# Two-layer transformer on eight cores: half of layer 0's looked-up weights decoded by TensorE from comparison planes

## The chip, the cores and the metric

One Trainium2 chip, all 8 cores. Each core computes 2 of the 16 images (sequences) and shares nothing with the others. The metric is the device time in microseconds (us) of the slowest core. Before the change it is 221.24 us, the median of three runs (220.41 to 221.31).

## The reference

The input is x of shape 16 x 256 x 256 (images, tokens, features). Each of two layers normalises its input and adds two branches to it:

- Layer 0: causal attention with 16 heads (W_qkv, W_proj), and a gated feed-forward network, `down(silu(gate(xn)) * up(xn))`, 688 wide, whose three weight matrices are looked up: `w = lut[idx]` with a table of 16 fp32 values and integer indices 0 to 15.
- Layer 1: causal attention with rotary embedding, and a mixture of 8 experts of width 176 (the two largest of 8 routing weights count), plus a shared expert of width 352.

Output: x after layer 1, in fp32.

## The kernel before

Every product is made to nearly fp32 precision: each operand is split into a rounded part `hi` and a rest `lo` (both in a 32-bit rounded type), and three products, hi*hi, hi*lo and lo*hi, are summed (`three`, lines 563 to 567). So each weight must be stored twice, hi and lo.

**Layer 0's weights.** Gate and up go into tile wA (2784 columns of 128 rows), down into wC (1536 columns). The indices arrive as 16-bit numbers and are decoded in four chunks of 1024, 1024, 1024 and 1248 columns (0: gate/up of tiles 0 and 1; 1: down of tiles 0 to 3; 2: gate/up of tiles 2 and 3; 3: all the rest). For each chunk DVE isolates the four bits of the index (BIT, line 871), ACT makes eight candidate planes, each one of a pair of neighbouring table values, chosen by bit 0 (VALUE, line 776: `lut + lutd * bit0`), and DVE folds the eight into one by seven predicated copies (SELECT, line 879). Then ACT rounds the result (WHI, line 781) and POOL subtracts to get the rest (WLO, line 1046).

**The work.** Images are r = 0, 1 in layer 0 and r = 2, 3 (the same two) in layer 1. Steps are named KIND:r:j. LNS and LNN normalise, X transposes, QK and V project, STK rearranges q and k by DMA (four groups of six DMAs), MAX and NM find the row maxima of the scores (MXM and STM add the mask), ST makes the scores, ACT their exponentials, PV multiplies with v, TR and OT transpose the outcome, PROJ projects it. G:r:j is gate and up of FFN tile j (12 products; 6 for the narrow last tile of layer 0), H splits its result into hi and lo, D:r:j is down (6 products, summed in `acc`). YP, YF and YA add sums to x. LOAD brings weights, HI and LO split them. WARM is eight products of zeros that keep TensorE active and go nowhere.

**What sets the order.** Five lists in `ORDERS` (lines 107 to 173), one for each engine and one for the DMA queue of SP, hold the steps; each engine works its list off strictly in order, and each step begins with waits on semaphores. Attention's products share two PSUM buffers, `pair[0]` and `pair[1]`, taken in turn by the steps of `UNIT_KINDS` in PE's order (`banks_free`, `read_out`): a step can start when the reader of the step two places before it is done. QK of image 1 is one of these, so the scores after it wait for DVE's reading of QK:1 (line 891). The weights of gu1_0 lie where the indices and candidate planes lie, so LOAD:gu1_0 waits for all chunks (lines 508 to 510), and the loads of layer 1 queue behind it on SP.

Of the kernel before, what the change touches and what calls it, by code (L numbers as in the profile page):

```python
# [65 lines left out]
DN_COL, GU_HALF = N_GU0, 2 * GU_TILE  # L66
CHUNKS = ((("A", 0, GU_HALF),), (("C", 0, 4 * D),), (("A", GU_HALF, GU_HALF),),
          (("A", 2 * GU_HALF, N_GU0 - 2 * GU_HALF), ("C", 4 * D, 2 * D)))
WIDTH = [sum(w for _, _, w in parts) for parts in CHUNKS]
IDX_AT = [sum(WIDTH[:c]) for c in range(len(CHUNKS))]  # L70
N_CHUNKS = len(CHUNKS)
CHUNK_OF_G, CHUNK_OF_D = (0, 0, 2, 2, 3, 3), (1, 1, 1, 1, 3, 3)
CHUNK_MAX = max(WIDTH)
# [7 lines left out]
PIECES = [("qkv0", "act", "dve"), ("wo0", "act", "dve"), ("qkv1", "act", "dve"),  # L81
# [1089 lines left out]
```

## Time and profile before

| | us |
|---|---|
| median of three runs | 221.24 |
| the profiled execution's own time | 220.72 |
| its span (first to last instruction, slowest core) | 219.0 |
| PE busy | 190.7 |
| DVE busy | 162.3 |
| ACT busy | 131.6 |
| POOL busy | 96.7 |
| SELECT (predicated copies on DVE, 28) | 38.3 |
| VALUE (on ACT, 32) | 39.1 |

How to read it: the profile is of one execution, and its engine times are sums over the whole span. Instructions of an engine overlap at their ends, so the time that one costs in a row of the same kind is read from start to start. An engine may be full in one stretch and idle in the next; the stretches of the span count, not the sums.

### The profile page before, as it was taken

Reading aid. Unit: us, or ns where it says so; the run is one execution under the profiler, and the core shown is the slowest. Engines: PE = TensorE matmul, PEld = TensorE weight load, DVE = VectorE, ACT = ScalarE, POOL = GpSimd, SP = SyncE. Lnnn points to the kernel's source line nnn. Section 1 sums busy time; section 2 is a strip of 40 time slices with the busy share of each in tenths; the row PEclk is TensorE's granted clock in tenths of the full one; section 3 lists DMA queues with packets and bytes.
Section 4 is the critical chain, followed back from the end, with each engine's and each line's share of the span. In section 5 each row is a group of like instructions: output and inputs, shape, how many; then the busy total and the mean of one; then the engine's idle time right before and its main releaser. Section 6 shows DMA issues by size and latency. Waiting matters only on the chain.

```text
span 219.0 us, 4589 instructions; the slowest of 8 cores (216.5 to 219.0 us)
## 1 busy us (share of the span) xinstructions
PE 190.7 (87%) x1706; PEld 163.3 (75%) x1706; DVE 162.3 (74%) x314; ACT 131.6 (60%) x224; POOL 96.7 (44%) x97
## 2 busy tenths in 40 slices
PE   0356298998999998998988998989999999999993
PEld 0355296684588987788977967878878988889993
DVE  1389999999699996647599483997696874345772
ACT  0699795987899758764866432437533546364320
POOL 5104004400243447164964995777781133273320
PEclk9988559998899999999999999999999999999999
DMA  3870356103657200697722577001653023000011
GB/s 97 223 250 0 58 97 104 33 4 49 107 89 164 82 18 2 190 250 288 197 91 41 93 201 154 0 1 28 106 101 63 0 72 128 0 0 3 0 48 51
DMA packets 10277, 19.07 MB, mean 87 GB/s; under 512 B 2560, under 2 KB 3984, under 8 KB 10000
## 3 DMA queue, kind: packets, MB, share of 16 engines
q1 hardware_dynamic: 10176, 18.68, 35.6%
q8 instruction: 14, 0.23, 0.4%
q0 software_dynamic: 80, 0.10, 0.2%
q14 instruction: 7, 0.06, 0.1%
HBM read 11.87 MB, written 0.54 MB: 57 GB/s over the span
## 4 chain that ended last, share of the span: by engine, by line
PE 52%; DVE 18%; SPq 3%; issue 3%; DMA 2%; ACT 2%; DVEq 0%
PE gu L565 5%; PE gu L566 5%; PE gu L567 5%; DVE values L879 4%; PE acc L565 4%; PE pv L681 4%; SPq L502 3%; PE acc L567 3%; PE acc L566 3%; PE pairb L655 3%; PE paira L655 2%; DVE mx L984 2%; PE pairb L565 2%; DVE mx L983 2%; DMA stk<-split 2%
## 5 line engine op out<-in xcount | busy, mean ns | idle before, releaser
L879 DVE COPY_PREDICATED values<-bits,values 128x1024 f32<-128x1024 uint16 (+1 forms) x28 | 38.3, 1393 | 3.0 <-ACT values L776 2.5
L565 PE MATMUL gu<-xT,wG 128*128 128x256 f32 x112 | 32.7, 292 | 0.0
L566 PE MATMUL gu<-xT,wG 128*128 128x256 f32 x112 | 31.5, 282 | 0.0
L567 PE MATMUL gu<-xT,wG 128*128 128x256 f32 x112 | 31.5, 281 | 0.0
L846 ACT ACTIVATE th<-gu 128x256 f32<-128x256 f32 (+1 forms) x40 | 15.3, 384 | 24.1 <-PE gu L567 23.9
L1059 POOL TENSOR_TENSOR hs<-hb,hs 128x256 fp32r<-128x256 f32 (+1 forms) x18 | 17.5, 979 | 26.6 <-ACT hs L855 26.5
L1089 POOL TENSOR_TENSOR hb<-hb,combB 128x256 f32<-128x256 f32 x22 | 17.8, 810 | 20.5 <-DVE hb L1022 19.1
L1015 DVE SCALAR_TENSOR_TENSOR th<-th,gu 128x256 f32<-128x256 f32 (+1 forms) x40 | 16.5, 413 | 12.6 <-ACT th L846 12.4
L855 ACT CAST hs<-hb 128x256 fp32r<-128x256 f32 (+1 forms) x40 | 16.0, 404 | 13.2 <-POOL hb L1089 9.0
L565 PEld LDWEIGHTS gu<-xT,wG 128*128 128x128 f32 x112 | 21.1, 188 | 1.0 <-DVE hb L1022 0.5
L566 PEld LDWEIGHTS gu<-xT,wG 128*128 128x128 f32 x112 | 21.2, 189 | 0.0
L567 PEld LDWEIGHTS gu<-xT,wG 128*128 128x128 f32 x112 | 21.1, 188 | 0.0
L776 ACT ACTIVATE values<-bit0b,lut,lutd 128x1024 f32<-128x1024 uint16 (+1 forms) x16 | 20.4, 1331 | 0.0
L776 ACT ACTIVATE values<-bits,lut,lutd 128x1024 f32<-128x1024 uint16 x16 | 18.7, 1233 | 2.6 <-POOL wA L1046 2.5
L1027 DVE TENSOR_TENSOR hs<-hb,hs 128x256 fp32r<-128x256 f32 x22 | 13.6, 625 | 8.5 <-ACT hs L855 8.4
L1046 POOL TENSOR_TENSOR wA<-values,wA 128x1024 fp32r<-128x1024 f32 (+1 forms) x3 | 6.5, 2163 | 28.6 <-ACT wA L781 27.7
L1053 POOL TENSOR_TENSOR wG<-rawG,wG 128x1024 fp32r<-128x1024 f32 x7 | 16.8, 2417 | 4.0 <-ACT wG L766 4.0
L1022 DVE SCALAR_TENSOR_TENSOR hb<-th,gu 128x256 f32<-128x256 f32 (+1 forms) x40 | 16.8, 421 | 2.4 <-POOL hs L1059 1.0
L565 PE MATMUL acc<-wA,hs 128*128 128x256 f32 x56 | 17.0, 303 | 0.3 <-DVE hs L1027 0.3
L828 ACT ACTIVATE prob<-pairb 128x768 f32<-128x768 f32 x17 | 13.8, 812 | 4.6 <-PE pairb L664 2.9
L711 PE MATMUL paira<-ident,xn 128*128 128x128 f32 x12 | 2.8, 379 | 15.2 <-DVE xn L937 15.2
L566 PE MATMUL acc<-wA,hs 128*128 128x256 f32 x56 | 15.6, 279 | 0.0
(199 smaller groups left out, 576.4 us busy)
## 6 DMA issues: line engine op xcount, KB each, us to landing
stk<-split SPq DMA_DIRECT2D x96, 64.0 KB, 2.3
rawG<-w_lin SPq DMA_DIRECT2D x7, 512.0 KB, 9.5
rawA<-w_lin SPq DMA_DIRECT2D x8, 256.0 KB, 4.5
combB<-comb_kept SPq DMA_DIRECT2D x2, 1024.0 KB, 6.2
rawQ<-w_lin SPq DMA_DIRECT2D x1, 776.0 KB, 5.7
idx<-idx SPq DMA_DIRECT2D x3, 256.0 KB, 7.1
rawB<-w_lin SPq DMA_DIRECT2D x1, 768.0 KB, 9.2
xt<-x_in SPq DMA_DIRECT2D x2, 256.0 KB, 5.6
```

What stands on the lines that cost most here:

```text
L565: pe.matmul(out, lhs(0), rhs(0), start=start, stop=False, **more)
L566: pe.matmul(out, lhs(0), rhs(1), start=False, stop=False, **more)
L567: return pe.matmul(out, lhs(1), rhs(0), start=False, stop=stop, **more)
L776: act.activation(value_of(r, j), bit_of(r, 0), ACT.Identity, scale=lutd[:, j:j + 1], bias=lut[:, 2 * j:2 * j + 1]).then_inc(value_done, 1)
L846: act.activation(th[rows, g % 2, :], gu[g % 2][rows, 0, :], ACT.Tanh, scale=0.5).then_inc(tanh_done, 1)
L855: act.copy(hs[rows, g % 3, 0, :], hb[rows, g % 2, :]).then_inc(h_hi, 1)
L879: dve.copy_predicated(value_of(r, kept), bit_of(r, bit), value_of(r, other)).then_inc(select_done, 1)
L1015: dve.scalar_tensor_tensor(th[rows, g % 2, :], th[rows, g % 2, :], 1.0, gu[g % 2][rows, 0, :], ALU.add, ALU.mult)\
L1022: dve.scalar_tensor_tensor(hb[rows, g % 2, :], th[rows, g % 2, :], 0.5, up_of(g, r, j), ALU.mult, ALU.mult).then_inc(hid_done, 1)
L1053: pool.tensor_tensor(piece(r, 1), raw_piece(r), piece(r, 0).bitcast(F32), ALU.subtract)\
L1059: pool.tensor_tensor(hs[rows, g % 3, 1, :], hb[rows, g % 2, :], hs[rows, g % 3, 0, :].bitcast(F32), ALU.subtract).then_inc(h_lo["pool"], 1)
L1089: pool.tensor_tensor(hb[:, g % 2, :], hb[:, g % 2, :], combB[:, j - TS, :], ALU.mult).then_inc(weighted, 1)
```

## The change

- Chunks 0 and 1 are now gate/up of tiles 0 to 3 (1024 columns each) and are decoded as before. Everything else (2272 columns: down of all tiles, gate/up of tiles 4 and 5) comes in five units, `DECODED`, four of 512 columns and one of 224.
- For a unit the indices of 32 rows are repeated on four groups of 32 partitions, for each quarter of the 128 rows: 128 partitions x 4 x 512 16-bit numbers, loaded by SP (QUAD). ACT subtracts the number of the partition group, 0 to 3 (SHIFT), and writes bf16. DVE compares with 0, 4, 8 and 12 (PLANE, four per unit), so a plane holds 1 where the index is 4v plus the group's number. PE multiplies each plane with a diagonal 128x32 table that holds the table values, as the sum of three bf16 pieces (DC: 4 planes x 3 pieces x 4 quarters = 48 matmuls of 512 columns; each quarter writes its own 32 PSUM partitions). ACT rounds the PSUM result (DC on ACT), DVE subtracts to get the rest (DC on DVE). TABLE on DVE builds the diagonal table once.
- DC takes its turn in the two PSUM buffers (`UNIT_KINDS`).
- qkv0 is loaded and split in two pieces, qk0 and v0. SP's first loads are now steps of its list, led by the indices; x of image 0 is the fifth DMA.
- LOAD:gu1_0 also waits for the last DC. LOAD:qkv1 waits for the last plane, as the repeated indices lie where qkv1 goes.
- All five orders are written anew, those of layer 1 too. WARM appears seven times ahead of layer 1 and four times at its start (before: ten and once).

The core of the diff:

```diff
-CHUNKS = ((("A", 0, GU_HALF),), (("C", 0, 4 * D),), (("A", GU_HALF, GU_HALF),),
-          (("A", 2 * GU_HALF, N_GU0 - 2 * GU_HALF), ("C", 4 * D, 2 * D)))
+CHUNKS = (("A", 0, 2 * GU_TILE), ("A", 2 * GU_TILE, 2 * GU_TILE))
+QUADS = LUT // 4
+PIECES_OF_VALUE = 3
+DECODED = (("C", 0, 2 * D), ("C", 2 * D, 2 * D), ("A", 4 * GU_TILE, GU_TILE),
+           ("A", 5 * GU_TILE, N_GU0 - 5 * GU_TILE), ("C", 4 * D, 2 * D))
 "sp":
+        IDX:0 LUT TABLE XL:0 QUAD:0 XL:1 IDENT LOAD:qk0 QUAD:1 IDX:1 LOAD:v0 MASKS LOAD:wo0 QUAD:2 QUAD:3 STK:0:0
+        QUAD:4 STK:0:1 STK:0:2 STK:0:3 NM:0:0 LOAD:qkv1 ROPE NM:0:1 STK:1:0 LOAD:gu1_0 STK:1:1 LOAD:gu1_5 STK:1:2
...
 "pe":
+        X:0 DC:0 QK:0 DC:1 WARM:2 X:1 WARM:5 DC:2 WARM:7 MAX:0:0 MXM:0:0 MAX:0:1 WARM:13 MXM:0:1 WARM:0 V:0 DC:3
+        WARM:4 MAX:0:2 WARM:10 MXM:0:2 MAX:0:3 MXM:0:3 MAX:0:4 MXM:0:4 NM:0:0 G:0:0 MAX:0:5 MXM:0:5 DC:4 MAX:0:6
+        MXM:0:6 D:0:0 MAX:0:7 MXM:0:7 ST:0:0 STM:0:0 ST:0:1 STM:0:1 NM:0:1 ST:0:2 STM:0:2 QK:1 G:0:1 ST:0:3 STM:0:3
+        PV:0:0 ST:0:4 ST:0:5 PV:0:1 STM:0:4 STM:0:5 G:0:2 G:0:3 PV:0:2 ST:0:6 MAX:1:0 STM:0:6 MXM:1:0 G:1:0 ST:0:7
...
 "act":
+        VALUE:0:0 VALUE:0:1 VALUE:0:2 SHIFT:0 VALUE:0:3 VALUE:0:4 X:0 HI:qk0 VALUE:0:5 SHIFT:1 HI:v0 DC:0 VALUE:0:6
+        VALUE:0:7 QK:0 SHIFT:2 DC:1 X:1 SHIFT:3 DC:2 VALUE:1:0 VALUE:1:1 V:0 VALUE:1:2 DC:3 WHI:0 SHIFT:4 VALUE:1:3
+        NM:0:0 VALUE:1:4 G:0:0 VALUE:1:5 H:0:0 VALUE:1:6 DC:4 VALUE:1:7 ST:0:0 ST:0:1 NM:0:1 ST:0:2 HI:qkv1 QK:1
...
 "dve":
+        BIT:0:0 BIT:0:1 DIFF TABLE LNS:0 BIT:0:2 BIT:0:3 SELECT:0:0 LNS:1 LNN:0 PLANE:0:0 PLANE:0:1 PLANE:0:2
+        PLANE:0:3 SELECT:0:1 X:0 LNN:1 LO:qk0 SELECT:0:2 PLANE:1:0 LO:v0 DC:0 PLANE:1:1 PLANE:1:2 PLANE:1:3 QK:0
+        SELECT:0:3 PLANE:2:0 DC:1 PLANE:2:1 BIT:1:0 PLANE:2:2 PLANE:2:3 SELECT:0:4 X:1 DC:2 PLANE:3:0 PLANE:3:1
+        MAX:0:0 SELECT:0:5 MAX:0:1 PLANE:3:2 PLANE:3:3 SELECT:0:6 BIT:1:1 DC:3 SELECT:1:0 MAX:0:2 MAX:0:3 MAX:0:4
+        PLANE:4:0 BIT:1:2 PLANE:4:1 PLANE:4:2 G:0:0 PLANE:4:3 MAX:0:5 SELECT:1:1 DC:4 MAX:0:6 MAX:0:7 SELECT:1:2
+        SELECT:1:3 SELECT:1:4 BIT:1:3 SELECT:1:5 SELECT:1:6 QK:1 G:0:1 G:0:2 LO:qkv1 MAX:1:0 G:0:3 G:1:0 MAX:1:1
...
 # SP: gu1_0 and qkv1 wait for the decode
+                        unit_filled(sp, ("DC", N_DECODED - 1, None))
+                elif name == "qkv1":
+                    sp.wait_ge(plane_done, QUADS * N_DECODED)
+                elif kind == "QUAD":
+                    if r >= 2:
+                        shift_done(sp, r - 2)
...
 # PE
+                elif kind == "DC":
+                    banks_free(pe, s)
+                    if r == 0:
+                        pe.wait_ge(table_step, 2 * PIECES_OF_VALUE)
+                    width = DECODED[r][2]
+                    for v in range(QUADS):
+                        pe.wait_ge(plane_done, QUADS * r + v + 1)
+                        for n in range(PIECES_OF_VALUE):
+                            for g in range(4):
+                                mm = pe.matmul(banks(s)[32 * g:32 * g + 32, 0, 0:width], table[:, n, v, :],
+                                               plane[:, v, g, 0:width], start=v == n == 0,
+                                               stop=v == QUADS - 1 and n == PIECES_OF_VALUE - 1, skip_group_check=True)
+                        if v < QUADS - 1:
+                            mm.then_inc(plane_read, 1)
+                    mm.then_inc(unit_ready, 1)
...
 # ACT
+                elif kind == "SHIFT":
+                    act.wait_ge(quad_loaded[r], 16)
+                    act.wait_ge(quad_table_loaded, 32)
+                    wait(act, plane_done, QUADS * r)
+                    act.activation(quads_of(offset, r), quads_of(quads[:, r % 2, :], r), ACT.Identity,
+                                   bias=quad[:, QUADS:QUADS + 1]).then_inc(shifted["act"], 1)
+                elif kind == "DC":
+                    unit_filled(act, s)
+                    act.copy(decoded_w(r, 0), banks(s)[:, 0, 0:DECODED[r][2]]).then_inc(decoded_hi, 1)
...
 # DVE
+                elif kind == "PLANE":
+                    shift_done(dve, r)
+                    if r and j == QUADS - 1:
+                        unit_filled(dve, ("DC", r - 1, None))
+                    elif r:
+                        dve.wait_ge(plane_read, (QUADS - 1) * (r - 1) + j + 1)
+                    dve.tensor_scalar(plane[:, j, :, 0:DECODED[r][2]], quads_of(offset, r), 4.0 * j, None, ALU.is_equal)\
+                        .then_inc(plane_done, 1)
+                elif kind == "DC":
+                    dve.wait_ge(decoded_hi, r + 1)
+                    dve.tensor_tensor(decoded_w(r, 1), banks(s)[:, 0, 0:DECODED[r][2]], decoded_w(r, 0).bitcast(F32),
+                                      ALU.subtract).then_inc(read_out(s), 1)
```

## Rows read from the trace of the kernel before

**Rows 1.** Spans of the cores: the slowest, with its mean granted clock.

```profile
core 7: 219.0 us, clock 0.961
```

**Rows 2.** The page's 40 slices: busy tenths of PE and DVE, granted PE clock.

```profile
PE   0356298998999998998988998989999999999993
...
DVE  1389999999699996647599483997696874345772
...
PEclk9988559998899999999999999999999999999999
```

**Rows 3.** Stretches: length; busy us of PE, PEld, DVE, ACT, POOL; clock; DMA.

```profile
0.00:57.50 57.50, 37.64 (x296) 29.64 (x296) 47.96 (x72) 41.84 (x44) 11.34 (x14) 0.85 0.41 92
57.50:102.10 44.60, 43.31 (x429) 36.19 (x426) 35.20 (x60) 33.95 (x57) 22.05 (x18) 1.00 0.52 133
102.10:140.00 37.90, 34.68 (x276) 30.90 (x274) 26.43 (x67) 19.51 (x42) 28.87 (x23) 1.00 0.49 120
140.00:210.00 70.00, 69.40 (x666) 61.12 (x667) 48.69 (x109) 35.07 (x81) 32.99 (x41) 1.00 0.18 39
```

**Rows 4.** Chain of waits, 8 to 60 us: start, us, what.

```profile
48.27 1.24 DVE split L891
```

**Rows 5.** DVE in time order, 0 to 90 us: start, us, line, operation.

```profile
11.32 1.32 DVE L879 COPY_PREDICATED values<-bits,values 128x1024 f32<-128x1024 uint16 x1 [2.47 <-ACT values L776]
12.53 0.69 DVE L942 TENSOR_TENSOR xT<-paira,xT 128x512 fp32r<-128x512 f32 x1
13.45 1.76 DVE L887 TENSOR_TENSOR wB<-rawB,wB 128x1536 fp32r<-128x1536 f32 x1 [0.23 <-ACT wB L766]
15.12 0.42 DVE L871 TENSOR_SCALAR bits<-idx 128x1024 uint16<-128x1024 uint16 x1
15.46 0.42 DVE L871 TENSOR_SCALAR bit0b<-idx 128x1024 uint16<-128x1024 uint16 x1
...
30.31 3.72 DVE L879 COPY_PREDICATED values<-bits,values 128x1024 f32<-128x1024 uint16 x3
...
56.71 0.41 DVE L1015 SCALAR_TENSOR_TENSOR th<-th,gu 128x256 f32<-128x256 f32 x1
```

**Rows 6.** Groups by line and shape, 0 to 80 us: busy us, mean ns.

```profile
L776 ACT ACTIVATE values<-bits,lut,lutd 128x1024 f32<-128x1024 uint16 x16 | 18.7, 1233 | 2.6 <-POOL wA L1046 2.5
...
L871 DVE TENSOR_SCALAR bits<-idx 128x1248 uint16<-128x1248 uint16 x3 | 1.4, 493 | 0.1
```

**Rows 7.** DMA issues: operation, count, size, median us to landing.

```profile
lut<-lut_in SPq DMA_DIRECT2D x1, 8.0 KB, 5.2
```

**Rows 8.** PE in time order: start, us, line, operation.

```profile
17.20 0.41 PE L567 MATMUL pairb<-xT,wB 128*128 128x256 f32 x1
17.41 0.41 PE L565 MATMUL pairb<-xT,wB 128*128 128x256 f32 x1
...
46.79 0.28 PE L566 MATMUL pairb<-xT,wB 128*128 128x256 f32 x1
46.90 0.28 PE L567 MATMUL pairb<-xT,wB 128*128 128x256 f32 x1
...
77.77 0.51 PE L655 MATMUL pairb<-stk 49*128 49x256 f32 x4
...
78.98 0.39 PE L565 MATMUL gu<-xT,wA 128*128 128x256 f32 x1
...
197.67 0.64 PE L681 MATMUL pv<-prob,vaug 128*32 128x256 f32 x8
198.13 0.40 PE L684 MATMUL pv<-prob,vaug 128*32 128x128 f32 x8
198.46 0.39 PE L565 MATMUL acc<-wA,hs 128*128 128x256 f32 x1
```

**Rows 9.** PE's weight loads in time order: start, us, line, operation.

```profile
56.73 0.16 PEld L681 LDWEIGHTS pv<-prob,vaug 128*32 128x32 f32 x8 [0.21 <-issue]
```

**Rows 10.** SP's queue in time order: start, us, line, operation.

```profile
22.92 15.91 SPq L502 DMA_DIRECT2D stk<-split x24
```

More of the change, by code:

```diff
@@ L80 @@
 N_GPIECE, N_DPIECE = NF[1] // 2, NF[1] // 2
-PIECES = [("qkv0", "act", "dve"), ("wo0", "act", "dve"), ("qkv1", "act", "dve"),
+PIECES = [("qk0", "act", "dve"), ("v0", "act", "dve"), ("wo0", "act", "dve"), ("qkv1", "act", "dve"),
           ("wo1", "act", "pool")] \
@@ L149 @@
+        G:3:13 H:3:13
     """,
     "dve": """
-        LNS:0 DIFF BIT:0:0 BIT:0:1 BIT:0:2 LNN:0 SELECT:0:0 X:0 LO:qkv0 BIT:0:3 BIT:1:0 SELECT:0:1 LNS:1 SELECT:0:2
-        SELECT:0:3 SELECT:0:4 QK:0 SELECT:0:5 SELECT:0:6 LNN:1 BIT:1:1 BIT:1:2 SELECT:1:0 BIT:1:3 SELECT:1:1 X:1
-        BIT:2:0 SELECT:1:2 SELECT:1:3 SELECT:1:4 MAX:0:0 MAX:0:1 MAX:0:2 SELECT:1:5 MAX:0:3 SELECT:1:6 MAX:0:4
-        MAX:0:5 MAX:0:6 MAX:0:7 BIT:2:1 SELECT:2:0 SELECT:2:1 SELECT:2:2 QK:1 BIT:2:2 SELECT:2:3 SELECT:2:4 BIT:2:3
@@ L155 @@
-        BIT:3:0 SELECT:2:5 SELECT:2:6 BIT:3:1 BIT:3:2 G:0:0 MAX:1:0 G:0:1 BIT:3:3 MAX:1:1 SELECT:3:0 MAX:1:2 MAX:1:3
-        G:0:2 G:0:3 MAX:1:4 SELECT:3:1 MAX:1:5 SELECT:3:2 MAX:1:6 SELECT:3:3 G:1:0 MAX:1:7 SELECT:3:4 G:1:1
-        SELECT:3:5 SELECT:3:6 TR:0 YP:0 G:1:2 OT:0 G:1:3 G:0:4 LO:qkv1 LO:wo0 G:0:5 YP:1 YA:0 YF:0 LNS:2 TR:1 LNN:2
-        OT:1 G:1:4 X:2 G:1:5 QK:2 ROT:2 G:2:0 YF:1 YA:1 G:2:1 LNS:3 ROTLO:2 LT:2 LNN:3 G:2:2 X:3 G:2:3 CT:2 MAX:2:0
-        MAX:2:1 G:2:4 MAX:2:2 MAX:2:3 H:2:3 G:2:5 H:2:4 G:2:6 QK:3 MAX:2:4 H:2:5 ROT:3 MAX:2:5 G:2:7 MAX:2:6 H:2:6
@@ new lines @@
+        G:1:1 MAX:1:2 LO:wo0 MAX:1:3 TR:0 G:1:2 MAX:1:4 MAX:1:5 YP:0 MAX:1:6 G:1:3 MAX:1:7 OT:0 G:0:4 YA:0 YP:1
+        G:0:5 YF:0 LNS:2 TR:1 LNN:2 OT:1 G:1:4 X:2 G:1:5 QK:2 ROT:2 G:2:0 YF:1 YA:1 G:2:1 LNS:3 ROTLO:2 LT:2 G:2:2
+        LNN:3 CT:2 G:2:3 X:3 G:2:4 MAX:2:0 MAX:2:1 MAX:2:2 MAX:2:3 H:2:3 G:2:5 H:2:4 G:2:6 QK:3 H:2:5 H:2:6 ROT:3
+        MAX:2:4 G:2:7 G:2:8 MAX:2:5 ROTLO:3 MAX:2:6 H:2:7 MAX:2:7 G:2:9 H:2:8 G:2:10 H:2:9 G:2:11 MAX:3:0 MAX:3:1
+        MAX:3:2 H:2:10 G:2:12 MAX:3:3 H:2:11 G:2:13 MAX:3:4 H:2:12 G:3:0 MAX:3:5 H:2:13 G:3:1 G:3:2 LT:3 G:3:3 CT:3
@@ L579, in _ @@
                     unit_read(pe, ("X", r, None))
-                    piece_ready(pe, ("qkv0", "qkv1")[r // B])
+                    piece_ready(pe, ("qk0", "qkv1")[r // B])
                     for qk in range(2):
@@ L591, in _ @@
                     unit_read(pe, ("X", r, None))
-                    piece_ready(pe, ("qkv0", "qkv1")[r // B])
+                    piece_ready(pe, ("v0", "qkv1")[r // B])
                     wide = D + NE if kind == "VR" else D
```

262 lines of the change are left out of this document (152 added, 110 removed).

## The prediction

> **What bounds the kernel now.** First the cores: 216.5 to 219.0 us, the slowest is core 7 [rows 1]. That is the profiled execution's span; its own time is 220.72, so 1.7 us lie around the span, and it stands 0.5 under the median of the runs, 221.24. I sum against 220.7.
>
> Then the slices of the page: DVE reads 8 or 9 from the third slice to the fifteenth but for one, PE from the sixth on, with a hole just ahead and a granted clock of 0.5 beside it [rows 2]. The stretches make that exact. Up to 57.5 us PE is busy for 37.6 us, and part of that is the filler WARM. From 57.5 (where PV:0:1 ends on PE) to 102.1 (OT:1) it is busy 43.3 of 44.6, to 140 for 34.7 of 37.9, then 69.4 of 70 [rows 3]. So PE sets the end, and its work has one late start: what matters is how much of PE's real work is behind it when it becomes full, and when that is. The chain of waits says what it waits for before that: QK:1's split on DVE, from 48.27 [rows 4], which lets go of the bank that the scores of image 0 need. DVE reaches it through its own list, full of decoding.
>
> **DVE up to QK:1.** From the two written orders, DVE's steps ahead of and with QK:1 differ so (prices are start to start, from [rows 5]):
> - BIT: ten before, eight after, at 0.34 (15.12 to 15.46): -0.7.
> - SELECT: 17 before (chunks 0 and 1 and three of chunk 2), 14 after (all of both chunks), at 1.2 (3.72 for three, less the overlap): -3.6.
> - PLANE: 20 new, sixteen of 128x2048 and four of 128x896, a tensor-scalar compare in 16 bits. The nearest row is BIT, the same instruction class with 16 bits in and out: 0.42 for 1024 columns, 0.49 for 1248 [rows 5, 6], so 0.26 to 0.33 ns a column; 2048 columns make 0.69 to 0.76, less 0.08 of overlap. I take 0.62 and 0.30: 16x0.62 + 4x0.30 = +11.1. Upper end: at one element per step like the 32-bit subtraction at 13.45 (1.76 for 1536, so 1.1 ns a column) a plane costs 2.3, and all of them 42. Lower end: BIT's own 0.34, +6.8, as if width were free. I take the middle because class and width type are BIT's.
> - DC subtraction out of PSUM: five, four with 512 columns; the X row has that shape, 0.69, so 0.62 start to start: +2.8.
> - TABLE: five tiny instructions, each with a wait on the one before, and one of 384 elements. No row shows it; between 0.8 (six overlapped small ones) and 3: +1.8.
> - LO:qk0 and LO:v0 in place of LO:qkv0 (1.76 for 1536 columns): one fixed part more, +0.1. G:0:0 (two instructions of 0.41) now comes ahead of QK:1: +0.8.
>
> Sum +12.3. LNS, LNN, X, QK and MAX are the same on both sides. In exchange the wait of 2.47 us for ACT's values at 11.3 [rows 5] goes, since LNS:1 and the table lie there now; but TABLE waits for two loads behind the indices and the table of values, and the nearest landing, that of the values, took 5.2 us from its issue [rows 7]; so of the 2.5 I count 2.2 as won. QK:1 ends on DVE at 49.5 + 12.3 - 2.2 = 59.6 instead of 49.5. The decode is then complete, while before, at these prices, 17 us of it are still to come. ACT is no bound there: 16 VALUE at 1.2 [rows 6], five SHIFT of at most 2.5 (two VALUEs' width) and casts make some 42 us. SHIFT runs ahead of its planes in ACT's order, with X, HI:qk0 and QK:0 queued behind it; that costs X:0 and QK:0 some 3 us each, which is inside the DVE sum, since DVE is full then.
>
> **PE up to there.** A DC unit is 48 matmuls into four groups of 32 columns. The nearest row is PV, which writes the same four groups: eight records of 256 columns in fp32 take 0.46 us (197.67 to 198.13) [rows 8]. Nearest by moving cost are the 256 columns of a 32-bit-rounded product, 0.118 a piece [rows 8]; taken one after another 48 of double width would cost 48x0.22 = 10.6, four at a time 2.65. PV taken singly by that price is at least 0.94, so the groups do run side by side. I take 2.7 and for all (4.4 units' width) 12 us. Before 59 us PE has room for it: the span's first 57.5 hold 20 us of idle time [rows 3] and 80 of the 88 filler products. So DC costs PE nothing on the path; without that cover it would cost 12.
>
> A rule speaks against it. PV loads weights of 32 columns ahead of each record, yet all eight of the first kind lie within 0.16 us [rows 9]. The Trainium skill says (TensorEngine Tiling (Array Packing), Restrictions and Gotchas) that column tiling excludes Fast Weight Load. If each of a DC unit's 48 loads then took 0.11 us and stood in line, a unit would take 5.3 us, not 2.7, and all units 23; the row shows loads of this shape overlapped, at 0.02 a piece, so I stay with 2.7.
>
> **From there on.** Before at 57.5, PE has done ST:0:0 to 0:5, PV:0:0, PV:0:1, G:0:0, G:0:1, QK:1. After at 59.6 it has the same without ST:0:4, ST:0:5 and PV:0:1 (2x0.6, from 77.77 to 78.98 for two with masks, and 0.8) and with D:0:0 (six at 0.118 = 0.7) [rows 8]. So it stands 1.3 us of work further back and 2.1 us later: +3.4. What follows to OT:1 is the same set of steps in both orders. Of the 44.6 us, 1.3 are visible idle time [rows 3], and since DVE has nothing of the table left, I count them as gone: +2.1. STK:1 starts at 59.6 and issues for 16 us as STK:0 does [rows 10], with four loads put between: MAX:1:6 gets its rows near 80. PE's list up to it holds 25 us of work from 59.6, so nothing is gained or lost there. The new LOAD:qkv1 ahead of NM:0:1 waits for the last plane, near 47, and NM:0:1 comes after 52, so it blocks nothing. Layer 1 has the same steps; its new order I price at zero, between -3.2 (all idle time from 102.1 to 140 [rows 3]) and +3. POOL loses two WLO, which nothing waits for any more. Forecast: 220.7 + 2.1 = **222.8**, slightly slower.
>
> **Rivals.**
> 1. *The stretch after 57.5 closes up (faster).* PE's work from 57.5 to 102.1, priced piece by piece: 186 products at 0.118 = 21.9; ten ST and eight MAX with masks at 0.6 = 10.8; six PV at 0.8 = 4.8; TR, OT, NM, two each, some 3.9: 41.4 of 44.6, so 3.2 us are gaps. If the whole of these goes, and with gu1's loads possible from about 62 instead of 87 the conversions leave POOL's and ACT's list ahead of layer 1 and its 3.2 us of idle time go too, the result is 220.7 + 3.4 - 3.2 - 3.2 = 217.7. It decides if the gaps are DVE's and POOL's, and not switches of shape on PE or the chain through ROT and LNS:3. For it: POOL is busy 28.9 of 37.9 us from 102 to 140 [rows 3]. Against: PE hardly waits there.
> 2. *QK:1 comes later still.* Between MAX:0:5 and ST:0:2 PE has little to do and the clock can fall to its lower level: in the hole before 26 us it did, 0.5 granted [rows 2], and products went from 0.118 to 0.21 [rows 8]. QK:1's 24 would cost 5.1 instead of 2.8; with a late LOAD:qkv1, whose HI stands ahead of QK:1 on ACT, 2 more: 225 to 227. The Trainium skill (TensorE: Matmul & The Clock Gate, HAM oscillation) tells the same of bursts with idle time between them; by it 225, by the full work that I count from 53 us on, 222.8.
> 3. *The change doesn't do what it says*: planes at half of BIT's rate add 0.53x16 + 0.25x4 = 9.5, so 232; DC groups one after another would add 8x4.4 = 35 to PE, of which some 14 have room, 243.
>
> **How the numbers follow.** Forecast 0.45 (its own range 220.5 to 225), rival 1 0.31 (214 to 220), rival 2 0.13, rival 3 0.11. A measurement here tells about 0.5% from no change: 220.1 to 222.3. Faster: nearly all of rival 1 and a little of the forecast, 0.33. Same: 0.21, most from the forecast. Slower: 0.46. The range leaves out half of rival 3, and the tail of rival 1: 215 to 232.
>
> **What would show it.** Right: DVE's QK:1 split ends near 60 us; a plane takes about 0.7 us; a DC unit's last step, after its last plane, is short and PE's time per unit at full clock about 2.7; PE is nearly full from 60 on; OT:1's transposes near 104. Wrong: QK:1 ends by 56 or after 63; planes above 1 us; PE idle from 60 to 100; or a layer 1 (from OT:1 to the end, 117 us before) that is shorter by more than 2 us, which is rival 1.

## The result: 225.1 us, slower by 1.6 per cent

The changed kernel takes 225.13 us (median of four runs, 223.78 to 226.37), the kernel before 221.28 in the same runs: ratio 1.016, 95% interval 1.012 to 1.020. The forecast was 222.8, slightly slower. Its side held, and so did its terms for DVE, for DC and for PE's work; the size is 2.3 us too low, as the start of the full stretch was put too early, more idle time was counted as gone than went, and one wait was not in the sum. Runs that were disturbed for reasons outside the kernel are left out of every comparison here.

The changed kernel's profiled execution took 223.78 us. Its cores: span and granted clock, then the page's 40 slices ([rows 1, 2] are those of before).

```profile
core 3: 221.9 us, clock 1.000
...
core 4: 219.8 us, clock 1.000
...
core 7: 219.8 us, clock 0.999
```

```profile
PE   0059989898999999898999899999999999999993
...
DVE  1789999999747573335678966988563885426653
...
PEclk9999999999999999999999999999999999999999
```

The hole in PE's row is gone, and so is the lowered clock of the first third: 1.0 in the mean on nearly all cores, where it was 0.96 to 0.98 over the span. DVE is at 9 from the fourth slice to the tenth. The stretches of the slowest core, core 3, cut at the same points of the program as [rows 3] (length; busy us of PE, PEld, DVE, ACT, POOL; clock; DMA):

```profile
0.00:59.70 59.70, 42.77 (x492) 28.09 (x492) 52.38 (x91) 43.86 (x46) 14.02 (x15) 1.00 0.48 123
59.70:104.00 44.30, 42.58 (x432) 34.94 (x429) 22.41 (x47) 26.61 (x51) 22.41 (x18) 1.00 0.58 152
104.00:140.00 36.00, 34.63 (x294) 31.94 (x292) 27.28 (x68) 14.44 (x34) 20.86 (x20) 1.00 0.39 87
140.00:212.00 72.00, 71.63 (x688) 62.94 (x686) 46.42 (x112) 35.75 (x82) 33.12 (x42) 1.00 0.18 43
```

PE's idle time after 59.7 us is 1.7, 1.4 and 0.4 us: PE still sets the end. DVE in time order shows the first unit's four planes and QK:1's split; PE in time order shows the second DC unit (at 22.86).

```profile
13.41 2.49 DVE L952 TENSOR_SCALAR plane<-offset 128x2048 bf16<-128x2048 bf16 x4
...
57.91 1.22 DVE L983 TENSOR_TENSOR split<-paira,split 128x1024 fp32r<-128x1024 f32 x1
```

```profile
22.86 2.77 PE L626 MATMUL pairb<-plane,table 128*32 128x512 bf16 x48
```

To see where the time went, three instants on every core of the profiled executions, the median of eight each: the start of QK:1's split on DVE, the start of QK:2's rope step on DVE (the first of layer 1 that waits for everything of layer 0), and the end.

| kernel | QK:1 | QK:2 | end | time, ratio [95%] |
|---|---|---|---|---|
| before | 48.3 | 107.5 | 217.9 | 221.3 |
| changed | 57.3 | 110.7 | 221.0 | 225.1, 1.016 [1.012, 1.020] |
| cast later (e1) | 57.1 | 109.9 | 220.2 | 224.5, 1.012 [1.007, 1.018] |
| one piece (e2) | 61.6 | 115.8 | 226.5 | 229.4, 1.035 [1.029, 1.040] |
| one piece and fillers (f4) | 59.3 | 112.8 | 223.2 | 227.8, 1.027 [1.021, 1.033] |
| narrow planes (e3) | 55.7 | 109.4 | 219.3 | 222.9, 1.006 [1.002, 1.009] |

QK:1 comes 9.0 us later and QK:2 only 3.2; layer 1 from there takes 110.3 us instead of 110.4. So on the median core the whole loss is there at QK:2, and the cores fall into two groups: on 1, 2, 4 and 7 QK:2's step starts at 109.2 to 110.1 (2.0 later than before in the median), on the other four at 111.2 to 112.1.

### The profile page after: what moved, and what is told of

Same layout as the page of the kernel before. It is cut to its first block, busy times and chain, and to the rows that moved or that the text cites. A ratio compares the mean times of both kernels' runs of the same rounds, so it can differ in the third digit from the quotient of the medians.

```text
span 221.9 us, 5075 instructions; the slowest of 8 cores (219.8 to 221.9 us)
## 1 busy us (share of the span) xinstructions
PE 198.1 (89%) x1946; PEld 164.2 (74%) x1946; DVE 152.6 (69%) x324; ACT 122.4 (55%) x216; POOL 92.0 (41%) x94
## 4 chain that ended last, share of the span: by engine, by line
PE 59%; DVE 22%; DMA 8%; issue 5%; ACT 4%; SPq 1%; POOL 1%; DVEq 0%; ACTq 0%; POOLq 0%
PE gu L604 7%; PE gu L606 6%; PE gu L605 6%; PE acc L604 4%; DVE values L972 4%; DMA rawA<-w_lin 4%; DVE plane L952 4%; DMA xt<-x_in 4%; PE pv L736 3%; PE acc L605 3%; PE acc L606 3%; DVE mx L1076 3%; PE pairb L710 2%; PE paira L710 2%; PE pairb L604 2%
## 5 line engine op out<-in xcount | busy, mean ns | idle before, releaser
L1157 POOL TENSOR_TENSOR hs<-hb,hs 128x256 fp32r<-128x256 f32 (+1 forms) x18 | 14.6, 809 | 30.2 <-ACT hs L919 30.1
L1144 POOL TENSOR_TENSOR wA<-values,wA 128x1024 fp32r<-128x1024 f32 x2 | 5.5, 2732 | 33.5 <-ACT wA L837 33.5
L1119 DVE TENSOR_TENSOR hs<-hb,hs 128x256 fp32r<-128x256 f32 x22 | 10.5, 483 | 12.3 <-ACT hs L919 12.3
L972 DVE COPY_PREDICATED values<-bits,values 128x1024 f32<-128x1024 uint16 x14 | 18.7, 1349 | 0.1
L892 ACT ACTIVATE prob<-paira 128x768 f32<-128x768 f32 x15 | 12.2, 813 | 8.7 <-PE paira L719 6.6
L604 PE MATMUL acc<-wA,hs 128*128 128x256 f32 x56 | 16.6, 297 | 0.0
L1177 POOL TENSOR_SCALAR_AFFINE_SELECT prob<-prob 128x512 f32<-128x512 f32 x16 | 10.4, 658 | 13.9 <-ACT prob L892 13.8
L605 PE MATMUL acc<-wA,hs 128*128 128x256 f32 x56 | 15.8, 282 | 0.0
L606 PE MATMUL acc<-wA,hs 128*128 128x256 f32 x56 | 15.8, 281 | 0.0
```

The lines of the kernel that those rows point to most:

```text
L604: pe.matmul(out, lhs(0), rhs(0), start=start, stop=False, **more)
L605: pe.matmul(out, lhs(0), rhs(1), start=False, stop=False, **more)
L606: return pe.matmul(out, lhs(1), rhs(0), start=False, stop=stop, **more)
L892: act.activation(prob[:, j % 4].rearrange("p a r c -> p r a c"), banks(s)[:, :, P:2 * S].rearrange("p r (a c) -> p r a c", c=P), ACT.Exp, ...
L972: dve.copy_predicated(value_of(r, kept), bit_of(r, bit), value_of(r, other)).then_inc(select_done, 1)
L1157: pool.tensor_tensor(hs[rows, g % 3, 1, :], hb[rows, g % 2, :], hs[rows, g % 3, 0, :].bitcast(F32), ALU.subtract).then_inc(h_lo["pool"], 1)
```

## Experiments

**1. What sets those four cores apart.** ACT of the slowest core in time order, and below it PE's row for PROJ:0:

```profile
90.96 0.62 ACT L823 CAST wA<-rawA 128x512 fp32r<-128x512 f32 x1 [1.94 <-DMA rawA<-w_lin]
91.48 0.40 ACT L919 CAST hs<-hb 128x256 fp32r<-128x256 f32 x1
91.79 0.38 ACT L910 ACTIVATE th<-gu 128x256 f32<-128x256 f32 x1
92.07 0.58 ACT L902 CAST oT<-pairb 128x512 fp32r<-128x512 f32 x1
```

```profile
93.47 0.36 PE L604 MATMUL pairb<-wA,oT 128*128 128x256 f32 x1 [1.06 <-DVE oT L1087]
```

The new order puts the cast HI:dn1_3 (90.96) on ACT ahead of H:1:3, G:0:4 and OT:0, and it waits 1.94 us for its load. The chain of waits has the load itself (start, us, what), one of seven that SP sends from 78 to 84 us:

```profile
82.19 8.74 DMA rawA<-w_lin
```

OT:0 runs at 92.07, and PE waits 1.06 us at PROJ:0 for what DVE makes of it. On cores 3, 5, 0 and 6 ACT has this wait (1.9, 1.8, 1.4, 0.9 us), on the other four it doesn't. PE loses 1.1, 0.9 and 0.5 us by it on the first three; on core 6 it has no such wait, and that core is late because its QK:1 is the latest of all (58.1). In e1 the cast goes behind them:

```diff
 "act":  ... ST:1:2 ST:1:3
-        HI:dn1_3 H:1:3 G:0:4 OT:0 NM:1:1 HI:gu1_6 HI:dn1_0
+        H:1:3 G:0:4 OT:0 NM:1:1 HI:gu1_6 HI:dn1_3 HI:dn1_0
 "pool": ... LO:gu1_5
-        LO:dn1_3 H:1:3
+        H:1:3 LO:dn1_3
```

> The changed kernel with one step of two lists moved: ACT's HI:dn1_3 (and POOL's LO:dn1_3) behind OT:0. In the profile of the changed kernel ACT stands 1.9 us at HI:dn1_3 until that load lands (0.9 to 1.9 us on four of the eight cores), with OT:0 and the exponentials queued behind it. Theory A (QK:1 on DVE comes 9 us later and PE is full from there; the wait on ACT is a second, smaller loss): 1 to 2 us faster than the changed kernel, 223 to 224, and no such wait on any core. Rival C (the wait for the load is the whole loss): 221.3, as before the change. Rival B (PE's added matmuls are the loss): no change, 225.

Measured: 224.48 us (six runs). No core's ACT waits for a load between 60 and 112 us any more, and QK:2 is at 109.9 in the median, 0.8 sooner. The median core's span, taken over the runs, goes from 220.9 to 220.3, the time by 0.65. So the wait is worth some 0.6 us, less than the 1 to 2 that theory A gave, and the intervals of the two ratios overlap. What remains at QK:2, 2.4 us, is the part that the prediction had summed to 2.1. The cast doesn't explain the whole second group, either: in e1 QK:2 is still at 110.7 to 111.2 on cores 0, 2 and 6. Core 6 has the latest QK:1 again, and core 2 waits at ST:1:0 for the rows of NM:1:0:

```profile
82.57 0.51 PE L709 MATMUL pairb<-stk 49*128 49x256 f32 x4 [1.11 <-DMA stk<-nmT]
```

**2. DC's products and the clock.** e2 leaves out two of the three pieces of the table's values, so that a DC unit has 16 matmuls.

```diff
-                        for n in range(PIECES_OF_VALUE):
+                        for n in range(1):
...
-                                               stop=v == QUADS - 1 and n == PIECES_OF_VALUE - 1, skip_group_check=True)
+                                               stop=v == QUADS - 1, skip_group_check=True)
```

> The changed kernel with the first of the three table pieces alone: 16 matmuls per DC unit instead of 48, 8 us less of PE work ahead of QK:1 (the decoded weights are then bf16). Theory A (DVE's list sets QK:1, PE has room): within 0.7 us of the changed kernel, 224.5 to 225.5, QK:1's split on DVE moves by less than 0.7 us. Rival B (the added PE work is the loss): 4 to 8 us faster, 217 to 221.

Measured: 229.41 us, 4.3 more with less work, which neither theory had. Core 0 from 30 to 60 us, in the changed kernel and in e2:

```profile
30.00:60.00 30.00, 27.95 (x318) 19.73 (x311) 29.12 (x46) 23.34 (x28) 5.21 (x3) 1.00 0.41 96
```

```profile
30.00:60.00 30.00, 25.55 (x206) 17.93 (x203) 26.99 (x44) 19.68 (x23) 3.54 (x2) 0.83 0.44 101
```

PE is 25.6 us busy instead of 28.0, and the granted clock is 0.83, a mean over stretches at 2.4 and at 1.2 GHz; on all cores it lies between 0.77 and 0.89. f4 puts 24 filler products on zeros behind each DC unit of e2 (three WARM steps more for each of the five units):

```diff
-        X:0 DC:0 QK:0 DC:1 WARM:2 X:1 ...
+        X:0 DC:0 WARM:20 WARM:21 WARM:22 QK:0 DC:1 WARM:23 WARM:24 WARM:25 WARM:2 X:1 ...
```

> The kernel with one of the three pieces of the table's values (a third of DC's products; the decoded weights lack their lower pieces), which took 229.4 us, and 24 filler products on zeros behind each DC unit (about 1.6 us at full clock; the two pieces left out took 1.85). Theory C (DC's products also keep PE's clock up; without them it fell to 0.77-0.89 between 30 and 60 us): the clock is 1.0 there again, QK:1 starts near 57 and the time is 224 to 226. Theory E (fewer products lose the time in another way, by the order of banks or steps): 228 to 230.

```profile
30.00:60.00 30.00, 27.99 (x291) 21.80 (x288) 27.71 (x44) 21.16 (x25) 3.64 (x2) 1.00 0.41 97
```

The clock is 1.0 again, and the median core gains 3.1 us over e2 (QK:2 112.8 instead of 115.8), of the 5.4 that it had lost there. The time, 227.8, gains 1.6 of 4.3 and is above the 224 to 226 expected; QK:1 comes at 59.3, 2 us later than with the real products. A likely reason, not shown apart, is that the fillers stand in PE's line behind a unit's last plane, where the real products run as the planes come. So theory C is shown for the clock and, on the median core, for somewhat more than half of e2's loss; the rest stays open. This bears on rival 2: the clock did not fall in the changed kernel, and it does fall when two thirds of DC's products go.

**3. Is it DVE's planes that hold QK:1?** e3 makes the planes of units 1 to 4 only 32 columns wide (the columns beyond keep old values), which takes away most of a plane's time and leaves everything else.

```diff
-                    dve.tensor_scalar(plane[:, j, :, 0:DECODED[r][2]], quads_of(offset, r), 4.0 * j, None, ALU.is_equal)\
+                    wide = DECODED[r][2] if r == 0 else 32
+                    dve.tensor_scalar(plane[:, j, :, 0:wide], quads_of(offset, r)[:, :, 0:wide], 4.0 * j, None,
+                                      ALU.is_equal)\
```

> The changed kernel with the planes of units 1 to 4 made for 32 of the 512 columns of each quarter only (the rest of the plane keeps unit 0's values, so those weights are wrong); every wait, transfer and matmul stays. DVE has 6.5 to 7 us less work ahead of QK:1. Theory A: QK:1's split on DVE 5 to 7 us earlier, near 51 us, and the kernel 4 to 6.5 us faster than the changed one, 219 to 221. Rival B (PE's added work is the loss, it is untouched here): no change, 225. Rival C (the wait for the load on ACT): at most 1 us faster.

Measured: 222.94 us, 2.2 less than the changed kernel, but QK:1 comes only 1.6 us sooner, not the 5 to 7 of theory A. DVE's waits on the slowest core between 16 and 56 us (what it waited for, total, times, longest); in the changed kernel the same view of its slowest core has no row at all:

```profile
DVE th L1109 <- ACT th L910: 1.7, 1, 1.7
DVE split L985 <- ACT split L850: 1.5, 1, 1.5
DVE mx L1077 <- PE paira L691: 1.4, 2, 0.9
DVE wA L958 <- ACT wA L846: 1.0, 1, 1.0
DVE wC L958 <- ACT wC L846: 0.9, 1, 0.9
```

```profile
27.96 12.69 SPq L517 DMA_DIRECT2D stk<-split  x18
```

DVE's relief turns into 6.5 us of waits for ACT and PE. SP issues STK:0's rows until 40.6 us (12.7 us for the last 18 transfers alone; in the changed kernel until 42.4), and the page's chain of the work that ended last goes in part through it instead of DVE, the changed kernel's first, e3's below:

```profile
PE 59%; DVE 22%; DMA 8%; issue 5%; ACT 4%; SPq 1%; POOL 1%; DVEq 0%; ACTq 0%; POOLq 0%
```

```profile
PE 50%; SPq 16%; DVE 15%; DMA 8%; issue 5%; ACT 3%; POOL 2%; DVEq 0%; ACTq 0%; POOLq 0%
```

So the prediction's way through DVE is the longest, but the next one lies only 1.6 us behind it.

**4. Is it QK:1's instant that counts?** Three kernels bring QK:1 forward. e4 moves unit 4's planes and its DC behind QK:1 (PLANE:4:0 to 4:3 ahead of G:0:1 on DVE, DC:4 behind PV:0:0 on PE, and LOAD, HI and LO of qkv1, which must wait for the last plane, later):

> The changed kernel with the planes and the product of decode unit 4 (wanted only by D:0:4, near 98 us) moved behind QK:1, and LOAD, HI and LO of qkv1, which must follow it, moved later. DVE has 3.0 us less ahead of QK:1; PE has the unit's 2.8 us in its full stretch instead. Theory A (end = QK:1 on DVE plus PE's work from there): QK:1 2.5 to 3 us earlier, end between 0.7 us faster and 1 us slower than the changed kernel, 224.4 to 226. If DVE's time alone counts: 3 us faster, 222. Rival B (PE's work counts wherever it stands): no change as well, but with QK:1 where it was.

Measured: ratio 1.048 [1.041, 1.056], far above all that was put. On cores 0, 5, 6 and 7 the granted clock falls as in e2, to 0.73 to 0.75 from 50 to 60 us, where DC:4 had stood, and QK:2 comes at 118.1 to 120.1. (In the two runs that the ratio stands on, seven and four of the cores have a mean clock below 0.99.) Core 0:

```profile
50.00:60.00 10.00, 9.84 (x70) 7.63 (x69) 7.55 (x8) 5.09 (x8) 1.07 (x1) 0.73 0.00 1
```

On the two foremost cores (3 and 4, clock 1.0) QK:1 is at 55.2, 2 us sooner, but QK:2 at 112.8, 3.3 later than on the level cores of the changed kernel. PE in time order on core 3:

```profile
57.15 2.77 PE L625 MATMUL pairb<-plane,table 128*32 128x512 bf16 x48
59.85 0.50 PE L709 MATMUL paira<-stk 49*128 49x256 f32 x4
61.33 0.50 PE L709 MATMUL pairb<-stk 49*128 49x256 f32 x4 [0.98 <-DVE wC L955]
```

DC's 2.8 us lie now in the full stretch, where nothing covers them, and the scores behind them wait for the unit's way through ACT and DVE (1 us). From QK:1 to QK:2 it is 57.6 us on these cores, 52.8 on the level cores of the changed kernel. DC's length and this wait make 3.8 of the 4.8 between them, so the rows agree with a DC that costs its length where nothing covers it; the later weights of qkv1 may have a part in the rest.

f3 moves QK:1 to right behind MAX:0:7 on PE and DVE and behind VALUE:1:7 on ACT, and on PE G:0:1 to behind ST:0:0 (with the moves of e1 and, on SP, NM:2:1 ahead of STK:3:0, which f2 has without QK:1's, see 5):

```diff
 "dve":
-        ... MAX:0:7 SELECT:1:2 SELECT:1:3 SELECT:1:4 BIT:1:3 SELECT:1:5 SELECT:1:6 QK:1 G:0:1
+        ... MAX:0:7 QK:1 SELECT:1:2 SELECT:1:3 SELECT:1:4 BIT:1:3 SELECT:1:5 SELECT:1:6 G:0:1
```

> The same two moves, and QK:1 sooner: on DVE right behind MAX:0:7 and ahead of five SELECTs, on PE right behind MAX:0:7's products, on ACT behind VALUE:1:7. QK:1's split then ends near 55 instead of 59. Theory W (from 45 us on PE is full, so only its work counts, not when QK:1 is done): the time is that of the two moves alone, within 0.7 us. Theory Q (QK:1 on DVE sets the start of the full stretch, as the prediction put it): 3 us less, 220. Third: the five SELECTs behind it make chunk 1 late, and G:0:2 waits: 1 to 3 us more.

Measured: 235.68 us, where f2 has 228.81. The third case, and dearer than put: WHI:1 on ACT waits for the last SELECT, which is now later than before, and stands ahead of ST:0:3; PE waits for ACT's exponentials, and the clock falls (0.50 from 65 to 70 us). ACT, then PE, core 0, in time order:

```profile
62.11 1.04 ACT L836 CAST wA<-values 128x1024 fp32r<-128x1024 f32 x1 [1.77 <-DVE values L971]
```

```profile
64.19 0.80 PE L709 MATMUL pairb<-stk 49*128 49x256 f32 x4 [3.55 <-ACT prob L891]
```

g3 mends that (WHI:1 behind PV:0:1 on ACT; on PE and ACT NM:0:1 and G:0:1 right behind QK:1 and all scores of image 0 ahead of G:0:2 and G:0:3; MAX:1:0 ahead of G:0:2 on DVE; e1's move beside it):

> QK:1 sooner again, in the kernel that has only HI:dn1_3 moved (224.48), and with what stopped the first try mended: there WHI:1 stood ahead of ST:0:3 on ACT and waited until 62 us for the last SELECT, PE waited 3.5 us for ACT and its clock fell to 0.5. Now WHI:1 stands behind PV:0:1, and G:0:2, G:0:3 behind ST:0:7 and MAX:1:0. QK:1's split near 54 instead of 57.5; judged by QK:2's rope step on DVE, 109.75 on the median core with HI:dn1_3 moved. Theory W (PE is full from 45 us on; what counts is its work, not QK:1's instant): 109.2 to 110.2. Theory Q (QK:1 on DVE sets the start of the full stretch, as the prediction put it): 107.0 to 107.8, its idle time between 45 and 104 (2.9 us) gone.

Measured: QK:1 at 53.8, QK:2 at 114.7; 228.75 us. Neither theory: PE, which had no gap of that size, is idle for 2.9 us between 60 and 70 (core 0: 3.05 and 4.01 of 5 us), waiting for WHI:1's other half on POOL and for small steps on ACT. With QK:1 3.3 us sooner than in e1, layer 0 ends 4.8 later. Both tries point to the end of DVE's decoding, not QK:1, as what sets the start of the full stretch: in the new order QK:1 is the step right behind the last SELECT, and both ways of putting it ahead made chunk 1 late, so that PE ran out of work. As other steps moved with it, this is not shown apart. For the prediction it is the same instant (59.1); as a handle to move the kernel by, QK:1 was the wrong one.

**5. Layer 1: are the slowest cores late for want of rows?** Core 1 of the changed kernel stands level with cores 2 and 4 at QK:2 and ends 1.1 and 1.6 us behind them. Its PE row at ST:2:4; below it the same step on core 0 of e1, and that core's stretches:

```profile
156.31 0.50 PE L710 MATMUL paira<-stk 49*128 49x256 f32 x4 [1.68 <-DMA stk<-nmT]
```

```profile
157.88 0.50 PE L709 MATMUL paira<-stk 49*128 49x256 f32 x4 [1.93 <-DMA stk<-nmT]
```

```profile
155.00:160.00 5.00, 3.07 (x38) 2.14 (x37) 1.83 (x4) 1.46 (x2) 1.24 (x3) 0.99 0.46 75
160.00:170.00 10.00, 10.00 (x78) 8.90 (x74) 5.37 (x13) 4.16 (x9) 6.41 (x9) 0.83 0.41 67
```

The rows of NM:2:1 are late by 1.7 and 1.9 us, and in the second case the clock of the next 10 us is 0.83; that core ends 3.8 us behind the median core. SP sends STK:3:0 (3.9 to 5.3 us of issuing) ahead of NM:2:1 now. f1 turns them round (`... NM:2:0 NM:2:1 STK:3:0 ...`), f2 with the move of e1:

> The changed kernel, with one step moved on SP's queue: NM:2:1 (the two row loads that the scores ST:2:4 to ST:2:7 wait for) again ahead of STK:3:0, whose six transfers take 3.9 to 5.3 us to issue. Theory L (late rows): in the changed kernel some cores wait 0.3 to 1.9 us at ST:2:4 for these rows, and where PE stood longest the granted clock of the next 10 us was 0.83; the slowest core of a run is one of these, up to 3.5 us above the median core. Then here no core waits there for a load, the largest span stands within 1.5 us of the median core in all runs (changed kernel: 0.8 to 3.7), and the median falls from 225.1 to 223.5-224.2. Theory N (the spread between cores has another cause, and STK:3's later rows cost as much at MAX:3): 224.8 or more, single cores still 3 us above the median core.

> NM:2:1 ahead of STK:3:0 on SP, and HI:dn1_3 (the cast that stood ahead of OT:0 on ACT and waited for its load) after HI:gu1_6. If the two waits are the two terms that the prediction lacked and they add: 225.1 less 0.7 (what the second alone gave) less 1.0 to 1.6: 222.8 to 223.4, and what is left over the kernel before is the 2.1 us that was predicted. If the late rows cost nothing, as the move of the cast alone: 224.5.

Measured: 229.65 and 228.81 us. The wait at ST:2:4 is gone, and a worse one stands at MAX:3:0, 3.3 to 3.4 us on every core, with the clock below 1 around it (0.66 to 0.83 from 155 to 165 us in f1). Theory N had the place (STK:3's later rows at MAX:3) but not the price; f2's two figures both missed. PE's waits and SP, core 7 of f1:

```profile
PE pairb L682 <- DMA stk<-split: 3.4, 1, 3.4
```

```profile
136.81 15.81 SPq L570 DMA_DIRECT2D stk<-nmT  x4
152.75 18.28 SPq L517 DMA_DIRECT2D stk<-split  x24
```

SP stands 15.8 us in the four transfers of NM:2:0 and NM:2:1, 13.1 of them in one wait for ACT to write the rows, and STK:3's rows start at 152.75 instead of 147.7 to 149.9. g1, with e1's move, lets ACT issue the two transfers of NM:2:1 itself:

```diff
+                    if (r, j) == (2, 1):
+                        unit_read(act, s)
+                        for r2 in range(2):
+                            act.dma_start(stkf[64 * r2 + 48:64 * r2 + 49, 0, HALF * j:HALF * (j + 1), :],
+                                          nmT[32 * j + HALF * r2:32 * j + HALF * (r2 + 1), :]).then_inc(nm_loaded[j], 16)
```

> The changed kernel with HI:dn1_3 after HI:gu1_6 (224.48 alone), and the two row loads of NM:2:1 issued by ACT itself behind the cast that makes them, so that neither they nor STK:3:0 stand behind the other on SP's queue. With NM:2:1 ahead of STK:3:0 on SP all cores waited 3.4 us at MAX:3:0 for a load; behind it single cores wait up to 1.9 us at ST:2:4. Theory L (SP's one queue makes one of the two late, and each such wait of PE is followed by 10 us at a granted clock of 0.54 to 0.83): now neither wait is there, no core has a clock under 0.995, the slowest core is within 1.5 us of the median core, and the time is 222.8 to 223.6. Theory N (the single late cores come from elsewhere): 224.3 to 225. The price of issuing on ACT is 1.3 us (2 x 0.65, as on SP) in a stretch in which ACT is busy for half.

Measured: 226.72 us, above both theories. No core waits for rows, but ACT is 2.1 us in issuing (row below, core 6) and H, G and PV stand behind it; PE waits 1.4 to 1.6 us for `hs` on every core, and on three the clock falls (core 6: 0.66 from 155 to 165).

```profile
152.42 2.10 ACTq L890 DMA_DIRECT2D stk<-nmT  x2
```

h1, with e1's move, leaves the queues and gives the rows time: G:2:12 ahead of ST:2:4 on PE's list.

> The changed kernel with HI:dn1_3 after HI:gu1_6 (224.48 alone), and on PE's list alone G:2:12 (12 products, 1.4 us) ahead of ST:2:4 instead of three steps behind MAX:3:0. SP's queue stays as it is; the rows of NM:2:1 get 1.4 us more to land. In the changed kernel's profile one core waits 1.7 us at ST:2:4 for them and ends 1.6 us behind cores that stood level with it at QK:2; with the cast moved one waits 1.9 us, its clock falls to 0.83 for 10 us, and it ends 3.5 us behind. Theory L (these waits are what sets the slowest core): no core waits over 0.5 us there, the slowest core is within 1.5 us of the median core, 222.8 to 223.8. Theory N (the clock falls on single cores also without that wait, or G:2:12's bank comes free too late): 224.2 to 225, and the slowest core 2 us or more above the median core in about half of the runs.

Measured: 224.93 us. No core waits for rows there; but each waits 1.1 us a little later for DVE's MAX, and the median core takes 1.2 us longer than in e1. The slowest core is 0.6 to 2.4 us above the median one in six runs, where four of the ten runs of the changed kernel and e1 had 3.6 to 4.4; a part of that is the higher median. It speaks for theory L on those outliers, but the time is theory N's, six runs are few, and e3, which keeps the rows in the late order, has no such outlier in ten (0.7 to 2.8). As the cure costs what it gains, it isn't settled. The kernel before has such a distance too (2.1 us in the median), so the late rows are at most a small part of the whole loss of 3.9 us.

g2, with e1's move, takes layer 1's order of the kernel before on all five lists, from QK:2 on:

> The changed kernel with HI:dn1_3 after HI:gu1_6, and from QK:2 on the order of the kernel before on every engine's list (SP's LOAD:dn1_6, LOAD:dn1_4 ahead of STK:2:0 again, NM:2:0 NM:2:1 ahead of STK:3:0; the casts that the changed order has made by then stay where they are; the three fillers more than before stay, behind G:2:1). Theory P (layer 1's new order is worth 0.4 us on the median core and costs up to 3.7 on a single one): median core 0.4 to 1.2 us longer from QK:2 to the end than the 109.8 of the changed kernel, but no core far above it: 223.5 to 224.5. Theory G (the new order of layer 1 hides a real gain): 226 or more. If layer 1's new order is a plain loss: under 223.

Measured: 227.69 us, as theory G has it, yet not for its reason. The loss stands in one place. DVE's four small products that make `comb` (x4), POOL beside them, and PE's next step, core 0; last the same DVE row of the kernel before:

```profile
120.19 3.35 DVE L1064 SCALAR_TENSOR_TENSOR comb<-ex,rsum,sel 128x8 f32<-128x8 f32 x4
```

```profile
120.90 2.48 POOL L1150 TENSOR_TENSOR wA<-rawA,wA 128x512 fp32r<-128x512 f32 x2
```

```profile
123.69 1.05 PE L660 MATMUL paira<-ident,comb 128*40 128x128 f32 x4 [3.37 <-DVE comb L1064]
```

```profile
119.34 0.64 DVE L973 SCALAR_TENSOR_TENSOR comb<-ex,rsum,sel 128x8 f32<-128x8 f32 x4
```

They take 3.35 us instead of 0.64 while POOL reads and writes two pieces of dn1, and end when POOL does (123.5 and 123.4); PE waits 3.4 us, and the clock from 120 to 130 us is 0.66. In the kernel before the same casts start after them. A seam of mine, then, and no measure of the two orders: from QK:2 to the end they take 110.3 and 110.4 us in the two kernels as they are.

None of the twelve beats the kernel before; of those that do all the work e1 is the best.

## Why the prediction was right, and where it was short

- **DVE up to QK:1**: split ends at 59.1 on the slowest core, forecast 59.6. DVE is busy 52.1 us up to there instead of 40.3 (core 7 before): 11.8 more, 12.3 put. It is idle 2.2 less, as put. A plane takes 0.70 us, 0.60 start to start (0.62 taken), the narrow one 0.43. Held term by term, with the middle value between bounds of 6.8 and 42.
- **DC on PE**: 2.77 us a unit, 2.7 taken, at nothing on the path. Held; e4 agrees with its price without cover. What was missed is that it gives something back: with a third of the products, or with DC:4 elsewhere, the clock falls (e2, e4); e2 loses 4.3 us, of which f4's fillers bring back 1.6. The sum had no such term: it took the fillers' room as free for DC and asked only whether there was enough.
- **+3.4 at 59.6, less 1.3 of idle time that closes**: the sum can be read on every core, from the end of PV:0:1 before, or of PV:0:0 changed, to the start of OT:1's transposes. In the median of the eight cores its start moves from 56.7 to 59.1, 2.5 later (2.1 put); PE's work in it goes from 42.5 to 43.9, 1.3 more (1.3 put); its idle time goes from 1.5 to 0.8, 0.6 less (1.3 put); OT:1 comes at 104.1 instead of 100.8, 3.2 later (2.1 put). So the work held; the start was put too small by 0.4 and the idle time that goes too large by 0.7. The instant before was read on core 7 alone, where the granted clock was 0.50 (1.2 GHz) from 53 to 55 us and PV:0:1 ended 0.9 later than on the median core. On core 4, whose ACT doesn't wait for the load, PE's idle time falls from 1.6 to 0.6 us. The rows, before and changed:

```profile
57.50:101.50 44.00, 42.37 (x418) 35.37 (x417) 35.92 (x62) 33.08 (x55) 22.37 (x18) 1.00 0.55 134
```

```profile
59.70:102.00 42.30, 41.72 (x420) 34.85 (x413) 22.50 (x47) 25.96 (x49) 21.80 (x19) 1.00 0.58 158
```

  On the four level cores QK:2 is 2.0 later, against 2.1 forecast; with the cast moved, 2.4 on the median core.
- **The idle time that stayed**: the prediction counted all 1.3 us as gone, because DVE has nothing of the table left. But only one of PE's two waits on core 7 was for DVE. The other is for ACT, at TR:1, and the change left it as it was. The two before, and the second on core 4 of the changed kernel:

```profile
83.30 0.63 PE L700 MATMUL pairb<-ident,o_tok 128*128 128x128 f32 x4 [0.58 <-DVE o_tok L990]
99.06 1.06 PE L692 MATMUL pairb<-ident,pvT 128*128 128x128 f32 x8 [0.58 <-ACT pvT L833]
```

```profile
100.22 1.06 PE L747 MATMUL paira<-ident,pvT 128*128 128x128 f32 x8 [0.58 <-ACT pvT L897]
```

- **The step that failed most plainly** is "What follows to OT:1 is the same set of steps in both orders", taken to mean that no new wait comes in. PE's set is the same, ACT's is not: casts of layer 1's weights were brought into this stretch, ahead of OT:0, and one waits for its load. The loads were weighed for what they do to STK:1's rows, not for who waits for them. On the slowest core the idle time is 1.7 us again and OT:1's transposes start at 105.5 instead of the forecast 104; e1 puts the price at some 0.6 us of the time.
- **Layer 1 at zero**: 110.3 for 110.4 us on the median core. Held there; one core with late rows at ST:2:4 (e1) ended 3.8 us behind the median core.
- **The base**: the sum stood on an execution of 220.7, 0.5 under the median of the runs; the changed kernel's profiled one is 1.3 under its own. Of the 2.3 us missed, 0.5 is this, 0.6 the cast, 0.3 the sum's own error at QK:2, all three estimates. The rest, near 0.9, stays open: the four runs differ by 2.6 us, and the distance of the slowest core from the median one (2.4 us where it was 2.1) is only a small part of it.
- **Rivals**: 1 (the stretch closes up, faster) did not come; 1.0 us of PE's idle time closed on a level core, of the 1.3 that the forecast had counted and the 3.2 that the rival put. 2 came out by its time (225), which is chance: its mechanism is not there, as the clock stayed up and HI:qkv1 found its data at 54.6. 3 did not come: with 48 matmuls in 2.77 us the four column groups run side by side.

## What to carry to other kernels

When an order is written anew, list for every step moved forward what it waits for, and who stands behind it: a cast that waits for its load costs nothing only as long as nobody urgent stands behind it. Before idle time is counted as gone, name for each wait the engine that ends it. Work that a change puts on TensorE can also hold up its clock, so leaving it out or moving it isn't free: here the granted clock fell to 0.73 to 0.89 when that was done. And in a schedule this tight a move by hand has a price on each of five lists; the instant of one step (QK:1) needn't tell when the work behind it can go on.

## What the hardware showed

- TensorE's clock: waits of 3.4 us in a full stretch (f1 at MAX:3:0, g2 at `comb`) came with a granted clock of 0.66 to 0.83 over the 10 us around and behind, and the median core's span was 5.0 and 4.3 us longer. With the 1.1 us of h1 it was 1.2 longer, and the clock fell on one core of eight (0.83). Of the longer waits, 1.7 us on core 1 of the changed kernel left it at 1.0, and 1.9 us on core 0 of e1 brought it to 0.83. The Trainium skill (TensorE: Matmul & The Clock Gate, HAM oscillation) tells of such falls after waits for DMA; here waits for DVE (3.4 us in g2) and ACT (3.5 us in f3) came with the same.
- DC loads weights of 32 columns ahead of each matmul, and the loads do not stand in line: 36 of them lie within 1.75 us, 0.05 a piece.

```profile
23.39 1.75 PEld L626 LDWEIGHTS pairb<-plane,table 128*32 128x32 bf16 x36 [0.19 <-DVE plane L952]
```

  The Trainium skill (TensorEngine Tiling (Array Packing), Gotcha 2) excludes fast weight loads with column tiling; by the 5.3 us that the prediction estimated for loads that stand in line the unit would take nearly twice its 2.77.
- DVE and POOL: an instruction of 128x8 on DVE took up to 1.3 us beside a POOL instruction on 128x512 (g2; the four 3.35 us together), and in the kernel before four took 0.64. The Trainium skill (SBUF — State Buffer, Who interferes with whom) says that a DVE instruction with two SBUF inputs contends with a GpSimd instruction that reads SBUF, that the shared ports are locked by one of the two, and that the order of issue decides which one waits; the row that ends with POOL's agrees.
